# A decoder layer on eight cores: four weight signs moved forward on ScalarE, and one product of TensorE cut in two

**Profile.** The page is one execution under the profiler, slowest core; times in us unless marked ns, Lnnn a source line. Parts: engine busy times, 40 slices in busy tenths (PEclk is TensorE's granted clock), DMA queues, the critical chain, the costliest instruction groups (busy, mean ns, idle before and its releaser), DMA issues.

```text
span 168.1 us, 3087 instructions; the slowest of 8 cores (166.8 to 168.1 us)
## 1 busy us (share of the span) xinstructions
PE 160.2 (95%) x1114; PEld 132.1 (79%) x1114; DVE 113.8 (68%) x240; ACT 114.2 (68%) x203; POOL 72.5 (43%) x78
## 2 busy tenths in 40 slices
PE   7989999999999999999999999999999998999791
PEld 7979999976899998787789978888885774567460
DVE  0479994999943699876351678777871882988731
ACT  4367675293375868799935796779778475989930
POOL 2832501972379750600030679997022125229200
PEclk9999999999999999999999999999999999999999
DMA  5999999999899999998668928999994003000003
GB/s 89 226 250 312 341 295 283 313 245 189 295 326 240 306 309 344 336 312 322 193 232 212 387 83 231 297 311 134 236 291 178 0 4 106 19 0 4 0 8 101
DMA packets 11711, 35.12 MB, mean 209 GB/s; under 512 B 1848, under 2 KB 3520, under 8 KB 11584
## 3 DMA queue, kind: packets, MB, share of 16 engines
q1 hardware_dynamic: 11664, 34.93, 69.9%
q10 hardware_dynamic: 32, 0.00, 0.0%
HBM read 34.43 MB, written 0.47 MB: 208 GB/s over the span
## 4 chain that ended last, share of the span: by engine, by line
PE 65%; ACT 6%; DVE 4%; issue 1%; DVEq 0%
PE psum L72 8%; PE psum L74 8%; PE psum L73 8%; PE psum L1382 7%; PE psum L1369 6%; PE psum L1348 4%; PE psum L1326 4%; PE psum L1409 4%; ACT w_q L695 4%; PE psum L1352 3%; PE psum L1490 3%; PE psum L1237 2%; PE psum L1227 2%; DVE w_lo L836 1%; ACT h_g L785 1%
## 5 line engine op out<-in xcount | busy, mean ns | idle before, releaser
L640 ACT ACTIVATE w_hi<-w_raw 128x1024 fp32r<-128x1024 f32 (+1 forms) x18 | 18.4, 1036 | 13.0 <-DMA w_raw<-in_w_split 12.9
L836 DVE TENSOR_TENSOR w_lo<-w_raw,w_hi 128x1024 fp32r<-128x1024 f32 x16 | 22.2, 1396 | 2.6 <-ACT w_hi L640 2.6
L972 DVE TENSOR_REDUCE small<-psum 112x1 f32<-112x750 f32 x16 | 14.9, 937 | 7.7 <-PE psum L1352 7.7
L736 ACT ACTIVATE prob<-psum,small 112x750 f32<-112x750 f32 x16 | 14.2, 885 | 6.5 <-DVE small L972 6.4
L72 PE MATMUL psum<-xt_hi,w_hi 128*128 128x224 f32 x64 | 17.9, 280 | 0.0
L73 PE MATMUL psum<-xt_lo,w_hi 128*128 128x224 f32 x64 | 17.6, 274 | 0.0
L74 PE MATMUL psum<-xt_hi,w_lo 128*128 128x224 f32 x64 | 17.6, 274 | 0.0
L573 POOL TENSOR_SCALAR f_raw<-f_raw,wq_inv 128x1024 f32<-128x1024 f32 x12 | 13.3, 1120 | 8.5 <-DVE o_f L1006 5.2
L691 ACT ACTIVATE f_raw<-f_raw 128x1024 f32<-128x1024 f32 x16 | 16.7, 1047 | 0.1
L695 ACT ACTIVATE w_q<-f_raw,magic 128x1024 bf16<-128x1024 f32 x12 | 13.6, 1144 | 0.0
L1369 PE MATMUL psum<-idn,prob 112*125 112x112 f32 x96 | 13.2, 273 | 0.1
(11 more groups left out here) (180 smaller groups left out, 428.3 us busy)
## 6 DMA issues: line engine op xcount, KB each, us to landing
f_raw<-in_w_ffn SPq DMA_DIRECT2D x28, 512.0 KB, 9.5
w_raw<-in_w_split SPq DMA_DIRECT2D x19, 512.0 KB, 9.0
w_raw<-in_w_ffn SPq DMA_DIRECT2D x4, 512.0 KB, 9.1
tab<-in_xpos SPq DMA_DIRECT2D x2, 896.0 KB, 11.8
dmat<-pw_scr SPq DMA_DIRECT2D x1, 1127.0 KB, 12.1
wq_f<-in_w_split SPq DMA_DIRECT2D x2, 512.0 KB, 12.3
w_raw<-in_w_split SPq DMA_DIRECT2D x6, 128.0 KB, 5.8
ctx_raw<-in_ctx_t SPq DMA_DIRECT2D x3, 188.0 KB, 4.8
```

Of the source, the lines that this page charges most:

```text
L640: act.activation(flat(w_hi, n), flat(w_raw, n), ACT.Copy).then_inc(w_hi_done, 1)
L736: act.activation(prob[:, u % PROB_SLOTS, :], score_row(u), ACT.Exp, bias=negmax[:, t, h:h + 1], accum_out=rsum[:, t, h:h + 1]).then_inc(ex ...
L836: dve.tensor_tensor(flat(w_lo, n), flat(w_raw, n), raw(flat(w_hi, n)), ALU.subtract).then_inc(w_lo_dve, 1)
L972: dve.tensor_reduce(negmax[:, t, h:h + 1], score_row(u), AX.X, ALU.max, negate=True).then_inc(max_done, 1)
```

**Old kernel.**

- median of 3 runs: 170.26 us (170.15 to 171.47)
- the profiled execution's own time: 169.89 us
- its span on the slowest core: 168.1 us (cores: 166.8 to 168.1)
- mean granted TensorE clock: 0.996 to 1.0 on every core
- TensorE busy: 160.2 us, 95%
- ScalarE busy: 114.2 us, 68%
- VectorE busy: 113.8 us, 68%
- GpSimd busy: 72.5 us, 43%

**Task.**

```python
def act_quant(x):
    scale = 127.0 / jnp.clip(jnp.max(jnp.abs(x), axis=-1, keepdims=True), EPS, None)
    xq = jnp.clip(jnp.round(x * scale), -128.0, 127.0)
    return (xq, scale)

def weight_quant(w):
    scale = 1.0 / jnp.clip(jnp.mean(jnp.abs(w)), EPS, None)
    wq = jnp.clip(jnp.round(w * scale), -1.0, 1.0)
    return (wq, scale)

def qlinear(x, w, b):
    xq, sx = act_quant(x)
    wq, sw = weight_quant(w)
    y = jnp.einsum('bsd,hd->bsh', xq, wq) / (sx * sw)
    return y + b

# x (8, 224, 512), ctx_768 (8, 750, 384), w1 (2048, 512), w2 (512, 2048)
x = x + attn(_layernorm(x), ...)
x = x + xattn(_layernorm(x), ctx_768, ...)
h = layernorm(_layernorm(x), gamma, beta)
h = qlinear(h, w1, b1)
h = jax.nn.gelu(h, approximate=False)
x = x + qlinear(h, w2, b2)
```

**Modification.** The signs of pieces 11 and 12 are made after that of piece 7, that of piece 13 after that of piece 8, that of piece 14 where that of piece 9 was. Those of 9, 10 and 15 move to the places that 10, 11 and 14 had; the places that 12, 13 and 15 had are empty. `Q_ORDER` follows, so TensorE and the loads wait for the new counts. Of the first tile's last product, the first two of four chunks are multiplied ahead of the second tile's turned rows, the rest behind them. The work done is the same.

```diff
-Q_ORDER = tuple(range(16))
+Q_ORDER = (0, 1, 2, 3, 4, 5, 6, 7, 11, 12, 8, 13, 14, 9, 10, 15)
 Q_ON_POOL = (0, 1, 2, 3, 4, 5, 11, 12, 6, 7, 13, 14, 8, 9, 10, 15)
...
-                     (pt_copy, 12), (exp, 14), (f_sign, 6), (f_sign, 7), (pt_copy, 13), (o_copy, 5), (exp, 15), (x2_copy, 0), (pt_copy, 14), (pt_copy, 15), (o_copy, 6), (r_copy, 1))
+                     (pt_copy, 12), (exp, 14), (f_sign, 6), (f_sign, 7), (f_sign, 11), (f_sign, 12), (pt_copy, 13), (o_copy, 5), (exp, 15), (x2_copy, 0), (pt_copy, 14), (pt_copy, 15), (o_copy, 6), (r_copy, 1))
...
             f_sign(8)
+            f_sign(13)
             x_quant(0, (0,))
             r_row(0)
             x_quant(0, (1,))
-            f_sign(9)
+            f_sign(14)
             gelu(0, 0)
...
             gelu(0, 3)
+            f_sign(9)
+            gelu(1, 0)
             f_sign(10)
-            gelu(1, 0)
-            f_sign(11)
             gelu(1, 1)
-            f_sign(12)
             gelu(1, 2)
-            f_sign(13)
             gelu(1, 3)
-            f_sign(14)
+            f_sign(15)
             h_quant(0, 2)
-            f_sign(15)
             h_quant(0, 3)
             h_round(1, 1)
             h_quant(1, 1)
...
-            def hidden(t, n):
+            def hidden(t, n, chunks=range(KC)):
...
-                for c in range(KC):
+                for c in chunks:
...
+                if KC - 1 not in chunks:
+                    return
...
             for n in range(NH - 1):
                 hidden(0, n)
+            hidden(0, NH - 1, range(KC // 2))
             turned_x(1)
             turned_r(1)
-            hidden(0, NH - 1)
+            hidden(0, NH - 1, range(KC // 2, KC))
             for n in range(NH - 1):
                 hidden(1, n)
```

**Predicted.** The prediction took ScalarE to set the pace at the FFN's end, its signs delaying GELUs and copies. Removing TensorE's waits, 1.14 + 0.32 = 1.46 us, gave 170.26 - 1.46 = 168.8 us, between 168.2 and 169.7.

**Outcome.** The edit saved 1.3% of the run time.

| | before | after |
|---|---|---|
| median, both kernels timed together | 170.2 us (169.82 to 171.47, 6 runs) | 168.14 us (167.84 to 168.73, 6 runs) |
| ratio | | 0.9872, 95% interval 0.9835 to 0.9909 |
| the profiled execution's own time | 169.89 us | 168.05 us |
| its span on the slowest core | 168.1 us | 166.3 us |
| mean granted TensorE clock | 0.996 to 1.0 | 0.996 to 1.0 |

The time fell by 2.06 us where 1.46 us was forecast.

What follows compares the result with a forecast made beforehand.

Steps and rivals of the forecast that it cites:

- this wait and this cure: FFN's end: TensorE idles 1.14 and 0.32 us for ScalarE's bf16 copies; taking three signs out there removes both.
- the sum: Whole kernel: 170.26 us before, minus 1.46 us of TensorE idle time, gives 168.8 us.
- both waits: TensorE's idle times of 1.14 and 0.32 us before two ScalarE copies at the FFN's end, claimed to go entirely.
- its bound for VectorE: Second tile's rounding: last row maximum waited only 0.42 us, so rounded rows come 0.4 to 0.5 us earlier, about 157.0.
- 2.66 and 1.78 us of idle time: ScalarE gaps ahead of 132.11 and 142.26 us, claimed to hold signs 11 and 12 (2.3 us) and sign 13.
- The slower outcome that was feared: Signs 11 and 12 leave about 0.4 us; a late rounded piece delays the FFN: about 172.0 us; over 1% slower: 0.04.
- I give it 0.1 us at most: First tile's cut product: fills TensorE's 0.41 us wait, but turned rows start no earlier, so 0.1 us at most.

**Why the prediction was nearly right, and where it fell short.**

**The main cause.** Taking signs out of ScalarE's way behind the first tile's last GELU made the kernel faster. Before, six signs stood between that GELU and the second of two copies that TensorE needed, and the change leaves three. TensorE stood idle for 1.14 and 0.32 us in front of those copies. With the signs moved and the product left whole, the part from the FFN's start to the last output (below, the last stretch) fell from 22.39 to 20.91 us, 1.48 us. The prediction named this wait and this cure, and had 1.14 + 0.32 = 1.46 us.

That the size agrees to 0.02 us is partly luck. Two errors of the sum nearly cancel. The idle time in the rows understates what was lost: TensorE's blocks of transposes follow each other after 1.25 us where nothing holds it, and here two distances were 2.59 and 1.56 us, 1.65 us too long together. And the prediction let both waits go with none in their place, though its bound for VectorE came close to one: with the signs moved, TensorE waited 0.17 us anew for VectorE's rounding of the second tile.

**The signs' new places were free.** The prediction said that 2.66 and 1.78 us of idle time would hold two signs and one. A kernel that made these three signs early and made them again at the old places took 1.0007 times the time of before (0.9987 to 1.0028), with a last stretch of 22.39 to 22.41 us and a mean span of the cores within 0.07 us of that of before. The slower outcome that was feared, a rounded piece coming late, didn't occur: ScalarE still waited 0.59 and 0.74 us behind them. Back to back a sign costs 1.04 us (139.21 to 140.25 us), not the 1.15 us of its row. The Trainium skill, "ScalarE: Activation LUTs", section "What ACT_TABLE_LOAD costs", gives 280 ns plus 0.833 ns per element for an activation whose bias is a per-partition pointer, with an overlap of about 93 ns back to back; for 1024 columns that is an estimate of 1.13 us and 1.04 us, and this trace agrees with both (1.13 to 1.15 and 1.04 us).

**The step that failed: "I give it 0.1 us at most".** This was the cut product, and the sum left even that out. It measured 0.21 us beside the moved signs (a last stretch of 20.70 against 20.91 us) and 0.39 us alone (22.00 against 22.39 us). The reason given was half right. VectorE's scale and rounding of the first tile do hang on the turned rows and came no earlier. But before the change TensorE arrived at the transposes of those rounded rows only after they were ready, being busy with a product of the second tile. The cut brought it there some 0.4 us earlier, now ahead of the rows; it waited 0.17 us for them, and 0.22 us were left at the second transposes. There VectorE takes them up, and two row maxima, the scale and the second tile's rounding follow without a wait. I had looked at the engine that produces the rows for those transposes (VectorE) and not at the one that executes them.

**The same step in VectorE's bound.** The prediction let the second tile's rounding come 0.4 to 0.5 us earlier, because the last row maximum had waited 0.42 us. It came 0.73 us earlier, 13.97 instead of 14.70 us after the FFN's start: 0.51 us with the signs alone, 0.22 us more by the cut. The 0.51 us is more than the idle time that the row shows, because in the trace of before (line below) the previous small operation started at 155.14 and lasted 0.15 us, while in the trace of after the maximum starts 0.07 us after the start of that same small operation (154.79 and 154.86 us). So 155.72 - 155.14 - 0.07 = 0.51 us. A row's idle time counts from the end of the row before it, and these rows overlap where nothing is waited for. TensorE's 1.14 us fell short in the same way. The Trainium skill, "Perfetto Trace Analysis", section "Per-instruction lifecycle: what the profiler-reported window actually captures", says that a row of this engine ends with the acknowledged write, while the next instruction may already begin its prefetch when the engine has finished executing; that fits VectorE's overlap of 0.08 us (154.79 + 0.15 - 154.86).

```profile
155.14 0.15 DVE L1091 TENSOR_SCALAR cs<-cs 112x1 f32<-112x1 f32 x1
...
156.96 1.32 DVE L1104 TENSOR_SCALAR h_g<-h_g,cs 112x512 f32<-112x512 f32 x2
```

**Three signs were taken out where two were enough.** The prediction did not ask how many the gain needs. With only two signs taken out the last stretch was 20.70 us as well, and the kernel took 0.9897 times the time of before (0.987 to 0.9924). After two, ScalarE no longer sets the end: it still holds one product of TensorE back by 0.09 us, and that vanishes in TensorE's wait for the second tile's rounding on VectorE.

**The larger part of the miss is the starting point.** The forecast was 168.8 us and the measured time 168.14, 0.66 us less. The last stretch accounts for 0.23 us of that (1.69 instead of 1.46 us, nearly all of it the cut). The other 0.43 us lie outside of what was changed. The sum began at 170.26 us, the median of 3 runs; in 24 and 17 further runs the kernel before took 169.43 and 169.53 us, while the changed kernel repeated at 168.14 and 168.18 us. Timed again, the change gave 0.9915 (0.9886 to 0.9943), after 0.9872 (0.9835 to 0.9909) the first time. The mean span of the eight cores, steadier than the slowest one, fell by 1.64 us in that second timing (167.10 to 165.46 us), give or take 0.12, as much as the last stretch did. So the change is worth about 1.7 us, 1.0% of the time, and the 2.06 us of the first medians hold some 0.4 us of scatter.

**What was not tried:** how to win back the 0.17 us that TensorE waits for each tile's rounded rows. Shortening one of the second tile's row maxima from 0.68 to 0.16 us gained nothing (20.70 us), since VectorE then waited 0.46 us for TensorE's transposes.

**What to carry to other kernels.**

When an engine's side work (here making weights ready) stands between the steps of a dependent chain, sum the time that the engine at the chain's end loses, and take off the wait that the next producer will cause. Here that was 1.65 - 0.17 = 1.48 us; the idle time in the rows, 1.46 us, came near it by two errors that cancel. Read the loss from start to start, against the distance of the same operations where nothing holds them. Then follow the chain one step further with the side work removed and ask of each step which of its two inputs arrives last, the data or the engine; a small fill of idle time on the engine that executes the step passes through as far as that engine is the later one (0.22 of 0.39 us here). Put small changes into marks inside the trace that all cores share: a stretch that is equal on eight cores to 0.02 us shows 0.2 us, where medians of the kernel before moved by 0.8 us between sets of runs. For the whole kernel, the mean span of all cores is sharper than the slowest one.

**What the runs showed of the hardware.**

The work from the FFN's start on repeats to 0.02 us over cores (22.38 to 22.40 us before) and over executions (20.69 to 20.71 us in two of the kernel after), while the moment at which a core reaches it varies by 1.4 us within one execution (140.85 to 142.26 us) at granted clocks of 0.996 to 1.0. From the last output's start to the end of the span it is 3.39 to 3.64 us, depending on the core. The scatter of this kernel's time thus arises mostly ahead of the FFN, and in the profiled executions before and after the slowest core is the one that arrives last.

TensorE's rows overlap where nothing is waited for. A block of transposes has a row of 0.55 us, and the product behind it starts 0.38 us after the block did (155.58 and 155.96 us with the signs moved alone), so idle time that is counted from a row's end is 0.17 us short.
